# Subtracting the row maximum of the attention scores on VectorE instead of TensorE, in the two 16-head phases of an eight-phase kernel

## Chip, cores, metric

One core of one Trainium2 chip. The metric is the device time of the whole kernel in microseconds (us), the median of the runs.

## The reference

The input x is 16 batches of 128 tokens with 128 features. Eight phases follow each other, each of the form x = x + tanh(gate) * f(norm(x)): four attentions in turn with four mixtures of experts or slots. Phases 4 and 6 are attentions of 16 heads with 8 features a head, between x and a second input (the context). Of phase 4, cut to what matters:

```
scores = einsum('bhqd,bhkd->bhqk', q, k) * scale
scores = where(mask == 0, -1e9, scores)
attn   = softmax(scores)                  # the maximum of a row is subtracted before exp
out    = einsum('bhqk,bhkd->bhqd', attn, v)
```

Phase 6 has no mask. Heads 0 to 7 work on all 128 tokens; heads 8 to 15 on every second one, and their result is interpolated back to 128.

## The kernel before

X stays in SBUF for all phases. A group is four batches (512 columns), and each phase does groups 0 to 3. Each engine has its own instruction list, written out by hand in one function per engine and phase; the order on an engine is the order in its list, and semaphores tie the engines together.

In phases 4 and 6 a group is 16 units (`NU`), numbered t = 0 to 15: a unit is one batch and four heads (a = t // 4 tells which four). Its scores fill a PSUM tile `SC[u % 2]` of 128 x 512; in phase 6 the units of a >= 2 have half the width (64 x 256). Phase 4 starts the tile with a product that adds the mask. There are two buffers each for scores (`SC`), exponentials (`es`, SBUF), turned exponentials (`PT` in PSUM, `pt` in SBUF) and results (`PV`).

`heads_pe` runs one step n per unit: `score(n)`, `shift(n-1)`, then the work of the group that falls to this step (transposes of the next group's normalised rows at t = 0, `next_rows`; projection of queries at 3; heads turned at 7; output product at 8; keys at 9; result at 11; values at 13), then `turn(n-2)` (transposes of the exponentials) and `weigh(n-3)` (product with the values), and at some steps `back_pe`. `heads_dve` takes, unit by unit, the row maximum of each head (L1733, into `mxh`), and after it the small jobs of that step: the low part of queries and keys, the division, the statistics behind unit 8, the finish of X behind unit 12, the copy of the values behind 14, and the normalisation of the next group's rows (L1722), two tiles behind unit 14 and two behind 15. `heads_act` takes the exponential of a unit (L1610), then copies the turned exponentials of the one before (L1620). `heads_pool` multiplies the keys with a head mask (L1687), four products to each a.

Shift: TensorE adds, with the matrix `minus_r` (minus the identity), the maxima `mxh` spread over each head's columns onto the scores in PSUM (L1486). The exponential waits for it (`shift_mm`), and `score(u)` waits until the exponential of unit u-2 has read the buffer (`heads_es_ready`).

Of the kernel before, what the change touches and what calls it, by code (L numbers as in the profile page):

```python
# [19 lines left out]
F32R = mybir.dt.float32r  # L20
ALU = mybir.AluOpType
ACT = mybir.ActivationFunctionType
AX = mybir.AxisListType

P = 128
# [11 lines left out]
HEAD_TILES = 4  # L37
# [100 lines left out]
def build(nc, small_d, const_d, constb_d, x_d, ctx_d, mask_d, moe_d, out_d, wrow_d):  # L138
    with ExitStack() as ctx:
        def sb(name, shape, dt=F32):  # L140
            return ctx.enter_context(nc.sbuf_tensor(name, shape, dt))
# [9 lines left out]
        def sem(name):  # L151
            if name not in sems:
                sems[name] = ctx.enter_context(nc.semaphore(name))
            return sems[name]
# [26 lines left out]
        ident = K("ident")  # L181
# [321 lines left out]
        def setup_dve(dve, st):  # L503
            v = nc.vector
            dve.wait_ge(sem("weights_loaded"), 16)
            dve.wait_ge(sem("const_rest_loaded"), 16)
            dve.wait_ge(sem("small_loaded"), 16)
            st.add(v.memset(mean_w[:], 1.0 / SLOTS))
            st.settle()
            v.tensor_scalar(slots[:], S("slot_init"), S("slot_scale"), None, ALU.mult).then_inc(sem("setup_slots"), 1)  # L510
            yield
            dve.wait_ge(sem("setup_mm"), 1)
            for k, w in enumerate((wqh, wkc, wvc, wvo)):
                st.add(v.tensor_copy(w[:], T[:, k * P:(k + 1) * P]))
            st.settle()
            v.engine_nop().then_inc(sem("setup_read"), 1)
            yield
            dve.wait_ge(sem("setup_mm"), 2)
            for k, b in enumerate(("qb", "kb", "vb", "bo4", "bo5", "bo6")):
                st.add(v.tensor_tensor(bcols[:, k:k + 1], T[:, k:k + 1], S(b), ALU.add))  # L520
            st.add(v.tensor_copy(hs_t[:], T[:, SLOTS:2 * SLOTS]))
            st.add(v.tensor_copy(mean_t[:], T[:, 2 * SLOTS:2 * SLOTS + 1]))
            st.settle()
            st.add(v.tensor_copy(bias2_in[0][:], bcols[:, 2:3].to_broadcast([P, P])))
            st.add(v.tensor_copy(bias2_in[1][:], S("ob").to_broadcast([P, P])))
            st.settle()
            v.engine_nop().then_inc(sem("setup_read"), 1)
            yield
            st.add(v.tensor_tensor(brz[:], S("bih", 0, 2), S("bhh", 0, 2), ALU.add))
            st.settle()  # L530
            dve.wait_ge(sem("setup_mm"), 3)
            st.add(v.tensor_tensor(b1x[:], T[0:SLOT_HID, 0:1], S("b1"), ALU.add))
            for c in range(2):
                st.add(v.tensor_scalar(gh_rz[:, c, :], T[:, SLOTS * (c + 1):SLOTS * (c + 2)],
                                       brz[:, c:c + 1], None, ALU.add))
            st.add(v.tensor_scalar(gh_n[:], T[:, 3 * SLOTS:4 * SLOTS], S("bhh", 2, 3), None, ALU.add))
            st.add(v.tensor_scalar(bias2[:], T[:, 2 * P:3 * P], tgate[:, 2:3], None, ALU.mult))
            st.settle()
            v.engine_nop().then_inc(sem("setup_read"), 1)
            yield  # L540
            for p, k in ((4, 3), (5, 4), (6, 5)):
                st.add(v.tensor_tensor(ybias[:, p:p + 1], bcols[:, k:k + 1], tgate[:, p:p + 1], ALU.mult))
            yield
            st.add(v.tensor_scalar(minus_r[:], ident, -1.0, None, ALU.mult))
            st.add(v.tensor_scalar(mtmp[:], mask_i[:], 0, None, ALU.is_equal))
            st.settle()
            st.add(v.tensor_scalar(maskb[:], mtmp[:].unsqueeze(1).to_broadcast([P, GB, P]), MASKED, None, ALU.mult))
            yield
            st.add(v.tensor_scalar(rtau[:], S("tau"), -1.0, None, ALU.mult))
            st.settle()  # L550
            st.add(v.tensor_tensor(rtau[:], rtau[:], S("tau"), ALU.max))
            st.settle()
            st.add(v.tensor_scalar(rtau[:], rtau[:], 0.1, None, ALU.add))
            st.settle()
            st.add(v.reciprocal(rtau[:], rtau[:]))
            yield
            st.add(v.memset(vh[0][:], 0.0))
            yield
            st.add(v.memset(vc[0][:], 0.0))
            st.settle()  # L560
            st.add(v.memset(vh[0][:, :, DK], 1.0))
            for k in range(2):
                st.add(v.memset(vc[0][k * HALF:(k + 1) * HALF, :, k * VW + DK], 1.0))
            st.settle()
            v.engine_nop().then_inc(sem("setup_done"), 1)
# [18 lines left out]
        for p, m in MOE.items():  # L584
# [5 lines left out]
                w=sb(f"w{p}", [P, GB, E]), tot=sb(f"tot{p}", [P, GB]), rec=sb(f"rec{p}", [P, GB]),  # L590
# [111 lines left out]
        class Stream:  # L702
# [43 lines left out]
            pe={1: ("k",), 2: ("v",), 4: ("xt",), 5: ("q",), 6: ("score",), 10: ("turn",), 11: ("av",), 12: ("out",)},  # L746
            act={1: ("k",), 4: ("xt",), 5: ("q",), 7: ("exp",), 10: ("turn",)},
            dve={0: ("stats",), 2: ("v",), 3: ("apply",), 6: ("max",), 8: ("norm",), 11: ("add_q",), 12: ("update",)},
# [520 lines left out]
        SC, PT, PV = B[0:2], B[2:4], B[4:6]  # L1269
# [5 lines left out]
        es = [area4.at_tile(13 + i, [P, TG]) for i in range(2)]  # L1275
# [6 lines left out]


        vc = [sb(f"vc{h}", [P, GB * HEADS // 4, 2 * VW]) for h in range(2)]
        mxh = [sb(f"mxh{i}", [P, HEAD_TILES], F32R) for i in range(2)]
        minus_r = sb("minus_r", [P, P], F32R)
        rden = sb("rden", [P, GB * HEAD_TILES])
        SCALEH = float(DK) ** -0.5
        QUADS = HEADS // HEAD_TILES
# [1 line left out]
        NALL = NG * NU  # L1291
# [14 lines left out]
        def unit(p, u):  # L1306

            g, t = divmod(u, NU)
            a, j = divmod(t, GB)
            return g, a, j, width(p, a)  # L1310
# [150 lines left out]
        def heads_pe(pe, p):  # L1461
            s0, e, eq, eu = runs(p)
            mm = nc.tensor.matmul
            pe.wait_ge(sem("constb_loaded"), 16)

            def score(u):
                g, a, j, w = unit(p, u)
                q = QUADS * g + a
                if j == 0:
                    pe.wait_ge(sem("heads_k_each"), eq + q + 1)  # L1470
                    pe.wait_ge(sem(f"heads_q{a}"), 16 * COPIES * (e + g + 1))
                if u >= 2:
                    pe.wait_ge(sem("heads_es_ready"), eu + u - 1)
                elif p == 4:
                    pe.wait_ge(sem("sg_ready"), len(STREAMS[0].chunks) - 1 + u)
                cols = slice(j * P, (j + 1) * P, P // w)
                out = SC[u % 2][0:w, 0:4 * w].rearrange("p (i k) -> p i k", i=HEAD_TILES)
                if p == 4:
                    mm(SC[u % 2][:], identb, maskb[:].rearrange("p a k -> p (a k)"), start=True, stop=False)  # L1479
                mm(out, qh[a][:, cols], k_each[a % 2][:, :, cols], start=(p == 6), stop=True)\  # L1480
                    .then_inc(sem("heads_score_mm"), 1)

            def shift(u):
                w = unit(p, u)[3]
                pe.wait_ge(sem("max_ready"), eu + u + 1)
                mm(SC[u % 2][0:w, 0:4 * w].rearrange("p (i k) -> p i k", i=HEAD_TILES), minus_r[0:w, 0:w],  # L1486
                   mxh[u % 2][0:w, :].unsqueeze(2).to_broadcast([w, HEAD_TILES, w]),
                   start=False, stop=True, skip_group_check=True).then_inc(sem("shift_mm"), 1)

            def turn(u):  # L1490
                w = unit(p, u)[3]
# [49 lines left out]
            for n in range(NALL + 3):  # L1541
                g, t = divmod(n, NU)
                if n < NALL:
                    score(n)
                if 0 <= n - 1 < NALL:
                    shift(n - 1)
                if g < NG and t == ROWS[g]:
                    next_rows(g)
                if g + 1 < NG and t == QUERY[g]:
# [38 lines left out]
        def heads_act(act, p):  # L1588
            s0, e, eq, eu = runs(p)
            for n in range(NALL + 3):  # L1590
# [13 lines left out]
                    result_act(act, 3, s0 - 1)  # L1604
                if n < NALL:
                    w = unit(p, n)[3]
                    act.wait_ge(sem("shift_mm"), eu + n + 1)
                    if n >= 2:
                        act.wait_ge(sem("heads_pt_mm"), eu + n - 1)
                    nc.scalar.activation(es[n % 2][0:w, 0:4 * w], SC[n % 2][0:w, 0:4 * w], ACT.Exp,  # L1610
                                         scale=SCALEH).then_inc(sem("heads_es_ready"), 1)
                u = n - 1
                if 0 <= u < NALL:
                    w = unit(p, u)[3]
# [100 lines left out]
        def heads_dve(dve, st, p):  # L1715
            s0, e, eq, eu = runs(p)
# [10 lines left out]
            for n in range(NALL):  # L1727
                g, t = divmod(n, NU)
                if t == 0:
                    st.restart()  # L1730
                w = unit(p, n)[3]
                dve.wait_ge(sem("heads_score_mm"), eu + n + 1)
                v.tensor_reduce(mxh[n % 2][0:w, :], SC[n % 2][0:w, 0:4 * w].rearrange("p (i k) -> p i k", i=4),  # L1733
                                AX.X, ALU.max).then_inc(sem("max_ready"), 1)
                if g + 1 < NG:
                    if t == QUERY[g] + 1:
                        compact_dve(dve, p, g + 1, "q")
# [514 lines left out]
```

## Time and profile before

| | us |
|---|---|
| median of 3 runs | 946.91 |
| lowest, highest | 945.11, 950.92 |
| profiled execution | 948.42 |
| its span, first to last instruction | 946.60 |

| engine | busy us | share of span |
|---|---|---|
| TensorE, products | 860.0 | 91% |
| VectorE | 526.4 | 56% |
| GpSimd | 470.4 | 50% |
| ScalarE | 408.7 | 43% |

The mean granted clock of TensorE is 0.939 of its full speed. Phase 4 runs from about 393 to 530 us of the span and phase 6 from about 622 to 765. Busy times are sums over instructions; products overlap in TensorE's pipeline, so the distance from start to start tells its pace better than their durations.

### The profile page before, as it was taken

To read this page: it belongs to the slowest core of one execution; us is meant where nothing else is said; L and a number is where in the kernel's file an instruction comes from. 1 tells how busy PE (TensorE), PEld (TensorE's weight loads), DVE (VectorE), ACT (ScalarE), POOL (GpSimd) and SP (SyncE) were. 2 spreads that over 40 slices of the span, in tenths; PEclk is the share of its full clock that TensorE was granted. 3 is DMA by queue.
4 is the path that set the end of the run, shared out by engine and by line. 5 is a ranking of instruction groups with operands and counts; after the bars stand their busy time and mean duration, and the time that the engine had idled before them with its cause. 6 is when DMAs were issued, how large, how long until landed. Compare 5 with 4: busy or idle time off the path is not lost.

```text
span 946.6 us, 13568 instructions
## 1 busy us (share of the span) xinstructions
PE 860.0 (91%) x4427; PEld 584.5 (62%) x4427; DVE 526.4 (56%) x1444; ACT 408.7 (43%) x729; POOL 470.4 (50%) x449
## 2 busy tenths in 40 slices
PE   5999999988999999989999866787988998799998
PEld 5866666656666666556666554654555666566664
DVE  6767464856655643546554574845455455474532
ACT  2334454535352423356667633253644653244231
POOL 5666656575736465726445030533244207555553
PEclk8999999999999999999999975588999999899999
DMA  8202201243131433223211120022122005223251
GB/s 306 92 2 89 79 12 57 89 141 101 45 115 64 135 101 106 77 49 82 68 47 44 42 101 6 17 68 68 45 73 63 23 4 178 88 94 125 63 162 57
DMA packets 44726, 75.29 MB, mean 80 GB/s; under 512 B 8976, under 2 KB 9360, under 8 KB 44528
## 3 DMA queue, kind: packets, MB, share of 16 engines
q1 hardware_dynamic: 44512, 74.42, 25.6%
q8 instruction: 36, 0.59, 0.3%
q14 instruction: 34, 0.28, 0.1%
q10 hardware_dynamic: 144, 0.01, 0.0%
HBM read 56.11 MB, written 1.51 MB: 61 GB/s over the span
## 4 chain that ended last, share of the span: by engine, by line
PE 55%; DVE 10%; ACT 4%; issue 2%; POOL 0%; DMA 0%; SPq 0%; ACTq 0%; another core or an unknown queue 0%; DVEq 0%; POOLq 0%
PE Y L947 11%; PE B L874 6%; PE B L872 6%; PE B L873 5%; PE B L1499 4%; PE B L1516 3%; PE B L1480 3%; PE B L1486 2%; DVE xhat L1722 2%; PE T L1325 2%; PE Y L1388 2%; PE B L1479 1%; PE Y L1459 1%; DVE mxh L1733 1%; DVE shared_r L1341 1%
## 5 line engine op out<-in xcount | busy, mean ns | idle before, releaser
L1187 POOL TENSOR_TENSOR shared<-shared,bcs 128x512 f32<-128x512 f32 x192 | 247.8, 1295 | 200.4 <-DVE shared L1224 181.7
L1224 DVE TENSOR_TENSOR shared<-shared,B 128x512 f32<-128x512 f32 x204 | 139.6, 686 | 210.0 <-PE B L874 163.5
L1073 ACT ACTIVATE shared<-B 128x512 f32<-128x512 f32 x204 | 121.8, 599 | 285.8 <-PE B L874 282.7
L947 PE MATMUL Y<-shared,down_lo 128*128 128x512 f32 x408 | 209.8, 600 | 0.0
L1687 POOL TENSOR_TENSOR shared_r<-shared_r,const 128x512 fp32r<-128x512 f32 (+1 forms) x128 | 115.5, 935 | 119.5 <-DMA shared_r<-shared_r 60.1
L1733 DVE TENSOR_REDUCE mxh<-B 128x4 fp32r<-128x512 f32 (+1 forms) x128 | 79.1, 620 | 116.5 <-PE B L1480 116.5
L1610 ACT ACTIVATE shared<-B 128x512 f32<-128x512 f32 (+1 forms) x128 | 69.7, 545 | 74.1 <-PE B L1486 72.9
L947 PEld LDWEIGHTS Y<-shared,down_lo 128*128 128x128 f32 x408 | 72.9, 191 | 21.2 <-issue 9.5
L1620 ACT COPY shared<-B 128x512 f32<-128x512 f32 (+1 forms) x128 | 64.7, 505 | 48.8 <-PE B L1499 48.6
L872 PE MATMUL B<-shared_r,gate_hi 128*128 128x512 f32 x102 | 80.9, 794 | 0.0
L872 PE MATMUL B<-x_lo,gate_hi 128*128 128x512 f32 x102 | 77.7, 762 | 0.4 <-ACT shared L1073 0.4
L1480 PE MATMUL B<-shared_r 128*128 128x512 f32 (+1 forms) x128 | 69.6, 546 | 5.0 <-POOL shared_r L1687 2.2
L1499 PE MATMUL B<-const,shared 128*128 128x128 f32 x448 | 73.7, 283 | 0.0
L1499 PEld LDWEIGHTS B<-const,shared 128*128 128x128 f32 x448 | 56.7, 146 | 20.3 <-issue 9.3
L1486 PE MATMUL B<-mxh,minus_r 128*128 128x512 f32 (+1 forms) x128 | 49.6, 387 | 5.2 <-DVE mxh L1733 5.2
L872 PE MATMUL B<-x_lo,up_hi 128*128 128x512 f32 x102 | 41.4, 406 | 1.0 <-DVE shared L1224 1.0
L1516 PE MATMUL B<-shared,vh 128*32 128x128 f32 x768 | 41.1, 286 | 0.3 <-ACT shared L1620 0.3
L874 PE MATMUL B<-x_hi,gate_lo_r 128*128 128x512 f32 x102 | 41.3, 405 | 0.0
L873 PE MATMUL B<-x_hi,gate_hi 128*128 128x512 f32 x102 | 41.1, 403 | 0.0
L874 PE MATMUL B<-x_hi,up_lo_r 128*128 128x512 f32 x102 | 41.0, 402 | 0.0
L873 PE MATMUL B<-x_hi,up_hi 128*128 128x512 f32 x102 | 41.0, 402 | 0.0
L872 PE MATMUL B<-shared_r,up_hi 128*128 128x512 f32 x102 | 40.3, 395 | 0.0
(298 smaller groups left out, 1527.0 us busy)
## 6 DMA issues: line engine op xcount, KB each, us to landing
bcs<-wrow SPq DMA_DIRECT2D x96, 256.0 KB, 3.5
shared_r<-shared_r SPq DMA_DIRECT2D x256, 64.0 KB, 2.0
bcs<-wrow SPq DMA_DIRECT2D x128, 128.0 KB, 2.9
gate_lo<-in_moe SPq DMA_DIRECT2D x9, 256.0 KB, 5.6
up_lo<-in_moe SPq DMA_DIRECT2D x9, 256.0 KB, 5.7
down_lo<-in_moe SPq DMA_DIRECT2D x9, 256.0 KB, 6.5
small<-in_small SPq DMA_DIRECT2D x1, 1372.5 KB, 11.8
X<-in_x SPq DMA_DIRECT2D x4, 256.0 KB, 5.4
```

What stands on the lines that cost most here:

```text
L872: nc.tensor.matmul(out, w_hi[w][:, cols], lo, start=start, stop=False)
L873: nc.tensor.matmul(out, w_hi[w][:, cols], hi, start=False, stop=False)
L874: return nc.tensor.matmul(out, w_lo[w][:, cols], hi, start=False, stop=stop)
L947: nc.tensor.matmul(Y[:], w_raw[2][:, at:at + P], hid[(n0 + c) % HIDDEN], start=(i == 0), stop=(i == m["NC"] - 1))\
L1073: nc.scalar.activation(sg[(n0 + n) % ACTIVE], B[n % GATES][:], ACT.Silu).then_inc(sem("sg_ready"), 1)
L1187: gp.tensor_tensor(hid[(n0 + n) % HIDDEN], hid[(n0 + n) % HIDDEN], bcs[(PLACE.k0[p] + r // m["PER"]) % BROADCAST], ALU.mult)\
L1224: nc.vector.tensor_tensor(hid[(n0 + n) % HIDDEN], sg[(n0 + n) % ACTIVE], up[:], ALU.mult)\
L1480: mm(out, qh[a][:, cols], k_each[a % 2][:, :, cols], start=(p == 6), stop=True)\
L1499: ins = nc.tensor.transpose(PT[u % 2][:, c], es[u % 2][:, c], ident)
L1610: nc.scalar.activation(es[n % 2][0:w, 0:4 * w], SC[n % 2][0:w, 0:4 * w], ACT.Exp, scale=SCALEH).then_inc(sem("heads_es_ready"), 1)
L1687: ins = nc.gpsimd.tensor_tensor(k_each[a % 2][:, i, cols], kh[a % 2][:, cols].bitcast(F32), K("rowmask")[:, i:i + 1].to_broadcast([P, TG * ...
L1733: v.tensor_reduce(mxh[n % 2][0:w, :], SC[n % 2][0:w, 0:4 * w].rearrange("p (i k) -> p i k", i=4), AX.X, ALU.max).then_inc(sem("max_ready"), 1)
```

## The change

VectorE now does two operations per unit: the maximum from PSUM as before, and then a `tensor_tensor` that subtracts the maxima, spread over each head's columns, from the scores in PSUM and writes the result to `es` in SBUF. ScalarE exponentiates `es` in place. TensorE's shift and the matrix `minus_r` are gone. The score buffer is free after the subtraction (semaphore `shifted_heads`) and no longer after the exponential. The wait for the turn of unit n-2, which frees `es`, moves from ScalarE to VectorE, between the maximum and the subtraction.

```diff
-            st.add(v.tensor_scalar(minus_r[:], ident, -1.0, None, ALU.mult))
...
-        mxh = [sb(f"mxh{i}", [P, HEAD_TILES], F32R) for i in range(2)]
-        minus_r = sb("minus_r", [P, P], F32R)
+        mxh = [sb(f"mxh{i}", [P, HEAD_TILES]) for i in range(2)]
...
                 if u >= 2:
-                    pe.wait_ge(sem("heads_es_ready"), eu + u - 1)
+                    pe.wait_ge(sem("shifted_heads"), eu + u - 1)
...
-            def shift(u):
-                w = unit(p, u)[3]
-                pe.wait_ge(sem("max_ready"), eu + u + 1)
-                mm(SC[u % 2][0:w, 0:4 * w].rearrange("p (i k) -> p i k", i=HEAD_TILES), minus_r[0:w, 0:w],
-                   mxh[u % 2][0:w, :].unsqueeze(2).to_broadcast([w, HEAD_TILES, w]),
-                   start=False, stop=True, skip_group_check=True).then_inc(sem("shift_mm"), 1)
...
-                if 0 <= n - 1 < NALL:
-                    shift(n - 1)
...
-                    act.wait_ge(sem("shift_mm"), eu + n + 1)
-                    if n >= 2:
-                        act.wait_ge(sem("heads_pt_mm"), eu + n - 1)
-                    nc.scalar.activation(es[n % 2][0:w, 0:4 * w], SC[n % 2][0:w, 0:4 * w], ACT.Exp,
+                    act.wait_ge(sem("shifted_heads"), eu + n + 1)
+                    nc.scalar.activation(es[n % 2][0:w, 0:4 * w], es[n % 2][0:w, 0:4 * w], ACT.Exp,
                                          scale=SCALEH).then_inc(sem("heads_es_ready"), 1)
...
-                v.tensor_reduce(mxh[n % 2][0:w, :], SC[n % 2][0:w, 0:4 * w].rearrange("p (i k) -> p i k", i=4),
-                                AX.X, ALU.max).then_inc(sem("max_ready"), 1)
+                scores = SC[n % 2][0:w, 0:4 * w].rearrange("p (i k) -> p i k", i=HEAD_TILES)
+                v.tensor_reduce(mxh[n % 2][0:w, :], scores, AX.X, ALU.max).then_inc(sem("max_ready"), 1)
+                if n >= 2:
+                    dve.wait_ge(sem("heads_pt_mm"), eu + n - 1)
+                dve.wait_ge(sem("max_ready"), eu + n + 1)
+                v.tensor_tensor(es[n % 2][0:w, 0:4 * w].rearrange("p (i k) -> p i k", i=HEAD_TILES), scores,
+                                mxh[n % 2][0:w, :].unsqueeze(2).to_broadcast([w, HEAD_TILES, w]), ALU.subtract)\
+                    .then_inc(sem("shifted_heads"), 1)
```

## Rows read from the trace of the kernel before

**Rows 1.** The page: chain of waits by engine, and the costliest groups.

```profile
PE 55%; DVE 10%; ACT 4%; issue 2%; POOL 0%; DMA 0%; SPq 0%; ACTq 0%; another core or an unknown queue 0%; DVEq 0%; POOLq 0%
...
L1486 PE MATMUL B<-mxh,minus_r 128*128 128x512 f32 (+1 forms) x128 | 49.6, 387 | 5.2 <-DVE mxh L1733 5.2
```

**Rows 2.** Windows, one group each: PE, PEld, DVE, ACT, POOL; clock, DMA.

```profile
462.00:496.00 34.00, 32.30 (x284) 21.68 (x282) 18.44 (x41) 22.40 (x42) 17.02 (x18) 1.00 0.26 63
690.00:725.00 35.00, 31.44 (x231) 19.74 (x230) 18.12 (x45) 18.24 (x41) 13.71 (x17) 0.95 0.26 63
```

**Rows 3.** Timeline, phase 4, a plain unit: start, duration, engine, line, operation.

```profile
469.73 0.39 PE L1479 MATMUL B<-maskb,constb 128*128 128x512 bf16 x1
...
470.19 0.38 PE L1486 MATMUL B<-mxh,minus_r 128*128 128x512 f32 x1
...
470.39 0.69 DVE L1733 TENSOR_REDUCE mxh<-B 128x4 fp32r<-128x512 f32 x1 [0.38 <-PE B L1480]
470.40 0.60 PE L1499 MATMUL B<-const,shared 128*128 128x128 f32 x4
...
471.29 0.39 PE L1479 MATMUL B<-maskb,constb 128*128 128x512 bf16 x1
```

**Rows 4.** Timeline, phase 4, end of a group (units 14, 15 and 0).

```profile
462.39 0.69 DVE L1733 TENSOR_REDUCE mxh<-B 128x4 fp32r<-128x512 f32 x1 [1.21 <-PE B L1480]
...
462.99 0.68 DVE L1370 COPY vh<-T 128x512 f32<-128x512 f32 x1
...
463.59 0.59 DVE L1722 TENSOR_SCALAR xhat<-X,mv,rstd 128x128 f32<-128x128 f32 x2
...
464.06 4.04 POOL L1687 TENSOR_TENSOR shared_r<-shared_r,const 128x512 fp32r<-128x512 f32 x4 [0.34 <-PE B L1480]
464.10 0.68 DVE L1733 TENSOR_REDUCE mxh<-B 128x4 fp32r<-128x512 f32 x1
...
464.70 1.48 DVE L1722 TENSOR_SCALAR xhat<-X,mv,rstd 128x128 f32<-128x128 f32 x2
...
466.33 0.63 PE L1528 MATMUL T<-const,xhat 128*128 128x128 f32 x4 [0.60 <-DVE xhat L1722]
```

**Rows 5.** Timeline, phase 6, a unit of half width.

```profile
692.06 0.32 PE L1486 MATMUL B<-mxh,minus_r 64*64 64x256 f32 x1
692.17 0.42 DVE L1733 TENSOR_REDUCE mxh<-B 64x4 fp32r<-64x256 f32 x1 [1.93 <-PE B L1480]
...
692.31 0.44 PE L1499 MATMUL B<-const,shared 128*128 128x128 f32 x2
```

**Rows 6.** Line view by form, VectorE (min/median/max) and ScalarE (busy, mean).

```profile
L1224 DVE TENSOR_TENSOR shared<-shared,B x204: 673/687/691, 31.8 to 934.0; 128x512 f32<-128x512 f32 x102
...
L1610 ACT ACTIVATE shared<-B 128x512 f32<-128x512 f32 x96 | 57.7, 601 | 53.4 <-PE B L1486 52.6
...
L1892 ACT ACTIVATE shared<-shared 128x512 f32<-128x512 f32 x4 | 2.5, 630 | 7.0 <-DVE shared L1975 7.0
```

**Rows 7.** Timeline, phase 4, VectorE: two operations, the second needs the first.

```profile
469.43 0.25 DVE L1405 RECIPROCAL rden<-Y 128x16 f32<-128x16 f32 x1
...
469.71 0.29 DVE L1408 TENSOR_TENSOR shared<-Y,rden 128x128 f32<-128x128 f32 x1
```

**Rows 8.** Timeline, phase 4: X's finish on VectorE, next values on TensorE.

```profile
458.49 0.68 DVE L252 TENSOR_TENSOR X<-X,T 128x512 f32<-128x512 f32 x1
...
459.95 1.05 PE L1347 MATMUL T<-small,CT 128*128 128x128 f32 x8
```

**Rows 9.** Phase 6: timeline of TensorE, then the window behind it.

```profile
661.35 1.09 PE L1528 MATMUL T<-const,xhat 128*128 128x128 f32 x4 [1.42 <-DVE xhat L1722]
662.23 0.64 PE L1499 MATMUL B<-const,shared 128*128 128x128 f32 x2
...
661.00:667.00 6.00, 5.65 (x25) 4.20 (x26) 2.48 (x6) 1.73 (x5) 2.12 (x3) 0.50 0.44 108
```

**Rows 10.** Timeline, phase 4: statistics behind unit 8 (their first part).

```profile
482.18 0.86 DVE L234 BATCH_NORM_STATS2 stats<-X 128x6 f32<-128x128 f32 x4
```

## The prediction

> **What bounds the kernel now.** I read the page's chain first. TensorE holds 55% of it, VectorE 10%, and the product that the change removes is one of the larger groups: 128 products in phases 4 and 6, 387 ns in mean [rows 1]. The windows come next: in a group of sixteen units of phase 4 TensorE is busy 32.3 of 34 us, VectorE 18.4 and ScalarE 22.4; in one of phase 6 TensorE is busy 31.4 of 35 us at a mean clock of 0.95, VectorE 18.1 [rows 2]. So TensorE sets the pace and VectorE is a little over half full. The timeline of one plain unit shows the pace [rows 3]: mask product to mask product takes 471.29 - 469.73 = 1.56 us. Of this 0.46 goes to the mask and score products, 0.21 to the shift (470.19 to 470.40, although its row says 0.38, because products overlap in the pipeline), and 0.89 to the turning and weighing. VectorE needs its 0.69 reduce and then waits. The last view is the stretch at a group's end, where VectorE has the next rows to normalise: TensorE stands 0.60 us there until they come [rows 4].
>
> **What is removed.** Per full unit TensorE loses 0.21 us of pace, per half-width unit of phase 6 0.25 (692.06 to 692.31) [rows 3, 5]. That is 96 x 0.21 + 32 x 0.25 = 28 us if TensorE alone counted. The one preparatory multiplication with -1 in phase 1 also goes; it lies among VectorE work that TensorE does not wait for at each step, and I count nothing (at most its half microsecond). ScalarE's wait on the turn moves to VectorE; the result type of the reduce changes nothing in its length.
>
> **What is added.** One subtraction per unit on VectorE. The trace has no such operation of 512 columns. The nearest row is the product of a PSUM tile and an SBUF tile of 512 columns: 673 to 691 ns over 204 instances [rows 6]. One of 128 columns with its second input spread in the same way took 0.29 [rows 7]; from there to 0.69 it is 0.40 us for 384 more columns, about a column per nanosecond, so spreading costs nothing visible. I take 0.69; the bounds are 0.67 and 0.69. It must follow its own reduce. A dependent pair shows what that costs: the reciprocal starts at 469.43 and takes 0.25, its product starts at 469.71, so a gap of 0.03 [rows 7]. An independent successor starts 0.60 after a reduce of 0.69 (462.39 to 462.99) [rows 4]. VectorE's share of a plain unit therefore grows from 0.60 to 0.72 + 0.60 = 1.32 us, and TensorE's falls to 1.56 - 0.21 = 1.35. They are even: a plain unit can save its 0.21, but VectorE then has nothing in hand. Over a group VectorE's busy time becomes 18.4 + 16 x 0.69 = 29.5 us of about 34 [rows 2].
>
> The loop over a score buffer stays inside two units: score issue to reduce 0.66 (469.73 to 470.39), 0.72, 0.69 and 0.08 to TensorE make 2.15, against 2 x 1.35 = 2.70. The slack of 0.55 covers only small jobs between units. The new wait for the turn stands ahead of the subtraction; behind it on VectorE's queue are the next reduce, and the small jobs for which TensorE waits. In plain units the turn (0.46 + 0.53 + about 0.1 after the mask product) comes before the reduce ends; where a projection stands ahead of the turn it holds the subtraction.
>
> ScalarE reads SBUF in place of PSUM. The rows have 601 ns for the exponential from PSUM and 630 ns for another function from SBUF with the same shape [rows 6], so 0 to +0.03 per unit, on an engine with a third of its time free: nothing. The Trainium skill (VectorE: DVE Perf Modes, section on the TRN2 errata) gives ScalarE 224 fixed cycles for SBUF input and 172 for PSUM input; by it the step would be an estimated 0.04 us, and the sum the same.
>
> **Where the saving goes.** I walked one group of phase 4 step by step with these durations: each start is the later of the engine's own queue and what it waits for. With the mask product of unit 1 at 0, the walk has that of unit 4 at 4.9, of unit 8 at 11.2, of unit 12 at 21.1, of unit 14 at 25.9 and of the next unit 1 at 34.0.
>
> From unit 1 to unit 14, thirteen shifts save 2.8 us. VectorE's small jobs stand behind the subtraction now. The finish of X started 1.46 us before the products that need it (458.49, 459.95) [rows 8]; it starts 0.72 later in its unit while TensorE is earlier, so TensorE stands some 0.8 us there. The transposition behind the low part of the keys loses 0.3. I get 1.7 us net saving (bounds 1.0 and 2.8).
>
> From unit 14 to the next group's unit 1, VectorE is the path: reduce, values, two normalisations, reduce, two normalisations, transposes; 462.39 to 466.33, 3.94 us [rows 4]. Two subtractions add 2 x 0.72 = 1.44, and VectorE comes to unit 14 0.2 late. The first pair of normalisations took 0.51 (463.59 to 464.10) and the second 1.40 (464.70 to 466.10); GpSimd's four products started at 464.06 [rows 4]. Moved later, both pairs lie beside GpSimd: up to +0.9. So +1.6 to +2.5 us, taken as 2.1; TensorE's stand goes from 0.60 to about 3 us. The Trainium skill (SBUF — State Buffer, section on the two separate sides) says that VectorE in its two-port mode and GpSimd hold one port pair by turns, the other blocked; by that rule, which these pairs bear out, the upper end holds, +0.4 us per group over my term.
>
> Phase 4 has four of the first kind, three of the second, and the normalisation at its start, which comes behind three subtractions (+1.5 by the same 0.72, less TensorE's gain): -6.8 + 6.3 + 1.5 = +1.0, less 0.4 for the last two units: +0.6. In phase 6 the half units need only 0.42 for a reduce [rows 5], so a subtraction adds about 0.11 + 0.33 = 0.44; the same walk gives +0.9 to +1.3 at each end of a group and 1.0 saved inside one (the upsampled heads pass TensorE, VectorE and TensorE in turn, each now behind a subtraction), with its start about even: 3 x 1.1 - 4 x 1.0 = -0.7.
>
> **The clock.** In phase 6 TensorE stood 1.42 us before the transposes at 661.35, and the granted clock was 0.50 (1.2 GHz) over the 6 us from 661 to 667 [rows 9]; the same four transposes took 1.09 us there and 0.63 in phase 4 [rows 4, 9]. TensorE was busy 5.65 of these 6 us, so the fall costs at most half of that, 2.8 us; as part of it is weight loads and waits that do not halve, I take two thirds, 1.9 (bounds 1.0 and 2.8). In the group of phase 4 the clock is 1.00 [rows 2], with a stand of 0.60 [rows 4]. With a stand of 3 us I expect the half clock behind each of its three group ends: 3 x 1.9 = 5.7 us. Phase 6 has that loss already; for longer stands I add an estimated 0.4 to each of three, 1.2 in all, with the bounds 0 and 1.9 for each.
>
> **Sum.** 0.6 - 0.7 + 5.7 + 1.2 = +6.8 us. On the profiled execution, 948.42 us (946.60 of span and 1.82 around it), this is 955.2. That execution lies 1.5 above the median, so from 946.91 I forecast 953.7.
>
> **Rivals.**
> TensorE stays the bound: all or half of the 28 us comes through, 919 to 935 us. For it speaks TensorE's 32.3 us of 34; against it the stand behind the normalisation, which is VectorE's already, and the even 1.32 and 1.35. 0.08.
> The clock holds: terms as above without the fall, or the fall hidden by slack on both sides, 947 (944 to 950). Against it speaks the fall behind 1.42 us in phase 6. 0.22.
> VectorE falls behind inside the group: one mechanism, the jobs between units (the statistics behind unit 8, 0.86 us for their first part alone [rows 10], low part, division) push the following score beyond its 0.55 slack and TensorE's stands at units 8, 11 and 13, which I put at 0.8 to 0.9, grow. It decides once one of them is as long as the 1.42 us behind which the clock fell [rows 9]. One more fall in each of the eight groups at 1.3 us net is +10: 964 (958 to 972). 0.27.
> My forecast, 949 to 958: 0.43. That the change does not do what it says has little room, the product is gone and the subtraction is there.
>
> **Range and chances.** A change under 1% (9.5 us) can't be told from none here. Leaving out the fastest rival and the far part of the slowest, the range is 944 to 966. Faster by over 1% is the first rival, 0.08. Slower by over 1% begins at 956.4: about 0.15 of my own case and the third rival, 0.15 x 0.43 = 0.06, and 0.27, so 0.33. Within 1%: 0.59.
>
> **What would show it.** Right: no 128 shift rows; subtractions of 0.69 us, some 0.72 behind their reduce; plain units of phase 4 at about 1.35; VectorE busy near 29 of 34 us; the row of waits for the normalisation grown to about 3 us at each end of a group, and a granted clock of 0.5 behind it in phase 4. Wrong: TensorE's periods in phase 4 shorter by over 2 us, or clock 1.00 in spite of the stand; a subtraction over 0.8; or stands over 1 us at the score products inside a group, which is the slow rival.

## The result and the profile after

The changed kernel takes 960.02 us in the median of 4 runs (954.98 to 962.75), the kernel before 946.01 (944.48 to 950.92) beside it. The ratio is 1.0133 with a 95% interval of 1.0076 to 1.0190: 1.3% slower. The profiled execution took 959.57 us, with a span of 957.8 and a mean clock of 0.923 in place of 0.939.

The page shows what moved. First the chain of waits by engine, then the groups of the subtraction and the exponential (busy us and mean ns of one; then the engine's idle time before them and what ended most of it):

```profile
PE 46%; DVE 18%; ACT 5%; issue 3%; POOL 0%; DMA 0%; SPq 0%; DVEq 0%; ACTq 0%; another core or an unknown queue 0%; POOLq 0%
...
L1725 DVE TENSOR_TENSOR shared<-B,mxh 128x512 f32<-128x512 f32 (+1 forms) x128 | 79.8, 623 | 49.9 <-PE B L1490 41.4
L1597 ACT ACTIVATE shared<-shared 128x512 f32<-128x512 f32 (+1 forms) x128 | 74.2, 580 | 61.7 <-DVE shared L1725 59.7
```

The chain was 55% TensorE and 10% VectorE [rows 1]; nine points went away on TensorE and eight came on VectorE. The subtraction is one of the costliest groups of VectorE, and it waited 41.4 us for TensorE's turns (L1490). In windows of the same kind and with the same columns as [rows 2] (busy time of PE, PEld, DVE, ACT, POOL, then the granted clock, the DMA share and GB/s):

```profile
462.00:496.00 34.00, 28.63 (x246) 17.89 (x244) 26.47 (x52) 20.80 (x38) 17.16 (x17) 0.95 0.24 59
692.00:727.00 35.00, 26.87 (x182) 17.49 (x183) 23.69 (x51) 15.64 (x36) 12.69 (x16) 0.80 0.25 61
```

TensorE's busy time in the group of phase 4 fell from 32.3 to 28.6 us and VectorE's rose from 18.4 to 26.5, but the window holds less of a group now. The clock fell from 1.00 to 0.95 there and from 0.95 to 0.80 in phase 6. The subtraction by its line (min/median/max ns of all shapes; then how long VectorE stood before it for the turn, and how often):

```profile
L1725 DVE TENSOR_TENSOR shared<-B,mxh x128: 416/692/694, 393.1 to 773.7; 128x512 f32<-128x512 f32 x96, 64x256 f32<-64x256 f32 x32
...
  PE B L1490: 41.4, 45
```

From the first to the last score product of a phase, the two profiled executions have 134.9 us before and 145.1 after in phase 4, and 136.7 and 142.4 in phase 6. All else together took 4.7 us less (675.0 and 670.3 us), and its code is the same but for one small multiplication in phase 1. In the traces of the fourteen kernels of this document these stretches took 666.9 to 676.5 us, with the clock at its half level for 65 to 92 us of them, and the long ones mostly have more of it (89 us before, 71 after). So the 4.7 us are scatter between executions.

Inside phase 4, this is the time from a unit's score product to the next one's, for the third of the four groups (us; step 0 is from unit 0 to unit 1, and unit 1 to unit 14 are the thirteen steps 1 to 13):

```
step           0    1    2    3    4    5    6    7    8    9   10   11   12   13   14   15   sum
before      3.27 1.57 1.56 2.43 2.05 1.57 1.57 2.00 3.22 2.42 2.05 2.78 2.05 2.45 1.57 1.60  34.1
after       6.28 2.39 1.35 2.20 1.83 1.35 1.48 1.96 3.88 2.20 1.83 3.21 1.83 3.03 1.34 1.35  37.5
turn first  6.95 1.72 1.35 2.21 1.83 1.35 1.40 2.04 3.37 2.21 1.82 2.29 1.82 2.49 1.34 1.38  35.6
norm early  2.38 1.35 1.35 2.20 1.83 1.35 1.53 1.96 3.88 2.20 1.82 3.21 1.83 3.54 1.77 1.96  34.2
both        2.45 1.35 1.35 2.21 1.83 1.35 1.44 2.04 3.36 2.21 1.83 2.29 1.83 2.99 1.79 1.96  32.3
```

(The last three lines are experiments 3, 4 and 7 below.) A plain step went from 1.56 to 1.35, as the shift's 0.21 said. Step 0 went from 3.27 to 6.28 and step 1 from 1.57 to 2.39, and steps 8, 11 and 13 grew by 0.66, 0.43 and 0.58. The end of that group in the timeline (start, duration, engine, line), which answers to [rows 4]:

```profile
504.27 0.68 DVE L1721 TENSOR_REDUCE mxh<-B 128x4 f32<-128x512 f32 x1
...
505.06 0.69 DVE L1725 TENSOR_TENSOR shared<-B,mxh 128x512 f32<-128x512 f32 x1
...
505.54 4.04 POOL L1674 TENSOR_TENSOR shared_r<-shared_r,const 128x512 fp32r<-128x512 f32 x4 [0.45 <-PE B L1478]
505.66 0.68 DVE L1368 COPY vh<-T 128x512 f32<-128x512 f32 x1
...
506.26 1.40 DVE L1709 TENSOR_SCALAR xhat<-X,mv,rstd 128x128 f32<-128x128 f32 x2
...
507.58 0.68 DVE L1721 TENSOR_REDUCE mxh<-B 128x4 f32<-128x512 f32 x1
...
508.36 0.69 DVE L1725 TENSOR_TENSOR shared<-B,mxh 128x512 f32<-128x512 f32 x1
508.97 0.94 DVE L1709 TENSOR_SCALAR xhat<-X,mv,rstd 128x128 f32<-128x128 f32 x2
...
510.06 0.63 PE L1519 MATMUL T<-const,xhat 128*128 128x128 f32 x4 [3.33 <-DVE xhat L1709]
...
511.16 0.69 DVE L1725 TENSOR_TENSOR shared<-B,mxh 128x512 f32<-128x512 f32 x1 [0.65 <-PE B L1490]
...
512.40 0.99 PE L1478 MATMUL B<-shared_r 128*128 128x512 f32 x1
```

Reduce at 504.27, subtraction at 505.06 and 508.36, two pairs of normalisations at 506.26 and 508.97, transposes at 510.06: TensorE stood 3.33 us where it had stood 0.60. Everything in these 5.8 us is VectorE's. Then the clock (columns as in the windows above, of which the third from the end is the clock), ahead of the stand and behind it:

```profile
488.00:505.00 17.00, 13.83 (x123) 8.88 (x123) 12.70 (x29) 10.94 (x20) 7.24 (x8) 1.00 0.23 57
509.00:516.00 7.00, 5.94 (x48) 4.15 (x48) 4.59 (x10) 3.57 (x7) 0.58 (x1) 0.76 0.30 74
```

It was 1.00 until the stand and 0.76 in mean over the 7 us from 509, in which the stand ends; the score product at 512.40 took 0.99 in place of 0.58. In phase 4 the clock was at its half level for 20.5 us from the first to the last score product, behind each of the three group ends and once in the first group; before, for none. In phase 6 it was 55 us in place of 27.

The last stretch of interest is step 8. First its stand in the kernel before, then the changed kernel:

```profile
482.27 1.13 PE L1459 MATMUL Y<-shared,small 128*128 128x512 f32 x2 [0.52 <-ACT shared L1454]
```

```profile
487.34 0.63 ACT L1597 ACTIVATE shared<-shared 128x512 f32<-128x512 f32 x1 [0.78 <-DVE shared L1725]
...
487.46 0.38 PE L1477 MATMUL B<-maskb,constb 128*128 128x512 bf16 x1
...
488.35 0.59 ACT L1395 COPY shared<-B 128x512 f32<-128x512 f32 x1
...
488.82 0.60 ACT L1452 COPY shared<-T 128x512 f32<-128x512 f32 x1
...
489.48 1.12 PE L1457 MATMUL Y<-shared,small 128*128 128x512 f32 x2 [1.41 <-ACT shared L1452]
...
491.07 0.69 DVE L1725 TENSOR_TENSOR shared<-B,mxh 128x512 f32<-128x512 f32 x1 [1.77 <-PE B L1490]
...
491.68 0.86 DVE L234 BATCH_NORM_STATS2 stats<-X 128x6 f32<-128x128 f32 x4
```

ScalarE takes the exponential of unit 6 at 487.34, when VectorE has delivered it; the copies that TensorE waits for stand behind it, so the output product starts at 489.48 with 1.41 us of stand, where it was 0.52 before. TensorE's turn of unit 6 is issued behind that product. The subtraction of unit 8 needs that turn, and starts at 491.07; the statistics, which need nothing, are behind it on VectorE's queue. VectorE, the fuller engine now, stands idle 1.77 us here for a buffer.

### The profile page after: what moved, and what is told of

Same layout as the page of the kernel before. It is cut to its first block, busy times and chain, and to the rows that moved or that the text cites. A ratio compares the mean times of both kernels' runs of the same rounds, so it can differ in the third digit from the quotient of the medians.

```text
span 957.8 us, 13439 instructions
## 1 busy us (share of the span) xinstructions
PE 839.0 (88%) x4299; PEld 566.9 (59%) x4299; DVE 600.4 (63%) x1571; ACT 410.5 (43%) x729; POOL 470.2 (49%) x449
## 4 chain that ended last, share of the span: by engine, by line
PE 46%; DVE 18%; ACT 5%; issue 3%; POOL 0%; DMA 0%; SPq 0%; DVEq 0%; ACTq 0%; another core or an unknown queue 0%; POOLq 0%
PE Y L946 11%; PE B L873 5%; PE B L871 5%; PE B L872 5%; PE B L1490 4%; DVE shared L1725 3%; DVE xhat L1709 2%; DVE mxh L1721 2%; PE B L1507 2%; PE B L1478 2%; PE T L1323 1%; DVE shared_r L1339 1%; PE Y L1386 1%; ACT shared_r L1333 1%; DVE stats L234 1%
## 5 line engine op out<-in xcount | busy, mean ns | idle before, releaser
L1725 DVE TENSOR_TENSOR shared<-B,mxh 128x512 f32<-128x512 f32 (+1 forms) x128 | 79.8, 623 | 49.9 <-PE B L1490 41.4
L1597 ACT ACTIVATE shared<-shared 128x512 f32<-128x512 f32 (+1 forms) x128 | 74.2, 580 | 61.7 <-DVE shared L1725 59.7
L1721 DVE TENSOR_REDUCE mxh<-B 128x4 f32<-128x512 f32 (+1 forms) x128 | 78.8, 616 | 22.4 <-PE B L1478 21.7
L1490 PE MATMUL B<-const,shared 128*128 128x128 f32 x448 | 80.2, 301 | 1.4 <-ACT shared L1597 1.2
L1478 PE MATMUL B<-shared_r 128*128 128x512 f32 (+1 forms) x128 | 74.0, 580 | 6.1 <-POOL shared_r L1674 2.7
L1490 PEld LDWEIGHTS B<-const,shared 128*128 128x128 f32 x448 | 62.2, 156 | 22.5 <-issue 10.5
L1507 PE MATMUL B<-shared,vh 128*32 128x128 f32 x768 | 43.8, 303 | 0.3 <-ACT shared L1607 0.3
```

Of the source, the lines that this page charges most:

```text
L1490: ins = nc.tensor.transpose(PT[u % 2][:, c], es[u % 2][:, c], ident)
L1721: v.tensor_reduce(mxh[n % 2][0:w, :], scores, AX.X, ALU.max).then_inc(sem("max_ready"), 1)
L1725: v.tensor_tensor(es[n % 2][0:w, 0:4 * w].rearrange("p (i k) -> p i k", i=HEAD_TILES), scores, mxh[n % 2][0:w, :].unsqueeze(2).to_broadcas ...
```

## The experiments

In all of them the kernel before ran on the same chip, and the ratios are against it.

**1. Phase 4 alone.** `shift` and the exponential from PSUM stay in phase 6; the subtraction is made where `p == 4`.

```diff
-                if 0 <= n - 1 < NALL:
+                if 0 <= n - 1 < NALL and not by_dve(p, n - 1):    # by_dve: p == 4
                     shift(n - 1)
```

> The subtraction is on VectorE in phase 4 only; phase 6 keeps the product on TensorE. In the changed kernel phase 4 is 10.2 us longer than before and phase 6 5.6 (from first to last score product), the rest 4.7 shorter, which I take for scatter. If both phases lose on their own, this kernel lies 8 to 11 us above before. If the loss of phase 4 is mostly scatter of one execution and the forecast's terms hold, it lies 6 above. If only phase 6 really loses (its clock falls for 55 us instead of 27), it lies within 3 of before.

Measured: 957.31 us, ratio 1.0103 (1.0064 to 1.0142). The loss of phase 4 is real and is about 10 us (6 to 13 by the interval).

**2. Four buffers for the exponentials.**

```diff
-        es = [area4.at_tile(13 + i, [P, TG]) for i in range(2)]
+        es = [area4.at_tile(i, [P, TG]) for i in (13, 14, 3, 4)]
...
-                if n >= 2:
-                    dve.wait_ge(sem("heads_pt_mm"), eu + n - 1)
+                if n >= 4:
+                    dve.wait_ge(sem("heads_pt_mm"), eu + n - 3)
```

> The changed kernel with four buffers for the exponentials, so that the subtraction of unit n waits for the turn of unit n-4 instead of n-2. Theory 'new wait' (the subtraction waits for the turn behind TensorE's group work: 41.4 us of such waits in the profile): the stands in front of the output product at unit 8 (1.4 us), the result at 11 (1.2) and the rows at unit 0 (3.3) shrink by about 0.7, 0.6 and 1 in each group, about 12 us in all with a fall of the clock less: 947 to 950. Rival 'chain' (the two subtractions between the last units and the normalisation are what counts, the waits are time VectorE has to spare): only what VectorE is late by at unit 14, 0.2 us a group, comes back: 957 to 960.

Measured: 953.4 us, ratio 1.0073 (1.0046 to 1.0100). It lies between the theories, 0.6% better than the change; the two intervals overlap, so a gain is likely and not shown. The waits of the window 428 to 530, in the changed kernel and then here (waiting line, releaser, us in total, times, longest):

```profile
DVE shared L1725 <- PE B L1490: 13.9, 16, 1.8
...
PE T L1519 <- DVE xhat L1709: 9.7, 3, 3.3
...
PE Y L1457 <- ACT shared L1452: 3.9, 3, 1.4
```

```profile
PE T L1519 <- DVE xhat L1709: 9.7, 3, 3.3
...
PE Y L1457 <- ACT shared L1452: 3.9, 3, 1.4
```

The subtraction's waits for the turn (13.9 us in that window) are gone, no row of them is left, yet the stands for the normalised rows (9.7) and for the heads (3.9) are what they were. In the third group step 11 lost 0.5 us and step 13 0.2, and step 8 nothing (3.88 in both). So the new wait alone is at most a smaller part of the loss.

**3. Turn first.** TensorE's turn of unit n-2 comes ahead of the group's work of its step.

```diff
+                if 0 <= n - 2 < NALL:
+                    turn(n - 2)
                 if g < NG and t == ROWS[g]:
                     next_rows(g)
...
-                if 0 <= n - 2 < NALL:
-                    turn(n - 2)
                 if 0 <= n - 3 < NALL:
                     weigh(n - 3)
```

> The changed kernel, with TensorE's turn of unit n-2 put ahead of the group's work of that step (rows, projections, result) instead of behind it. Theory 'new wait': VectorE's subtraction is released earlier by the 0.4 to 0.9 us of that work and by TensorE's stand in front of it, gain 6 to 12 us: 948 to 954. Rival 'chain': no gain, 957 to 962, since the transposes of the rows wait for the normalisation as before, and what stands ahead of them moves behind.

Measured: 937.8 us, ratio 0.9911 (0.9885 to 0.9936), far better than either theory had it. The waits in the same window:

```profile
PE T L1519 <- DVE xhat L1709: 9.7, 3, 3.4
...
PE Y L1457 <- ACT shared L1452: 2.2, 3, 0.8
...
DVE shared L1725 <- PE B L1490: 0.3, 2, 0.2
```

The wait for the turn is gone and the stand for the heads fell from 3.9 to 2.2; steps 8, 11 and 13 in the table lost 0.5, 0.9 and 0.5. The turn also comes ahead of ScalarE's copy and of `weigh`, which four buffers do not help; that the gain comes this way is not shown by itself, but control 8 has it without the subtraction. The stand for the rows, 9.7, is untouched.

**4. Early normalisation.**

```diff
-                if t == 14 and g < NG - 1:
+                if t == 11 and g < NG - 1:
                     apply(s0 + g + 2, (0, 1))
-                if t == 15 and g < NG - 1:
+                if t == 12 and g < NG - 1:
                     apply(s0 + g + 2, (2, 3))
```

> The changed kernel with the normalisation of the next rows moved from behind units 14 and 15 to behind units 11 and 12. Its data are ready behind unit 9 (statistics behind unit 8, GpSimd's power 1 us). Theory 'chain': TensorE's stand of 3.3 us (phase 4) and some 4 us (phase 6) at each of the six group ends goes, and the falls of the clock behind it: 6 x 3 us and 6 x 1.9, less what the same work costs where it now stands (up to 1.9 us each): 935 to 942, below before. Theory 'new wait': the stand becomes one somewhere else, 952 to 960.

Measured: 939.43 us, ratio 0.9929 (0.9900 to 0.9957). The waits:

```profile
DVE shared L1725 <- PE B L1490: 8.4, 8, 1.8
...
PE Y L1457 <- ACT shared L1452: 3.9, 3, 1.4
PE T L1345 <- DVE X L252: 3.4, 3, 1.3
```

The stand for the normalised rows has no row any more, and step 0 went from 6.28 to 2.38, step 1 from 2.39 to 1.35. What comes late now is the finish of X (3.4 us in three stands of step 13). The chain theory holds for the ends of the groups. Control 6 asks whether the gain belongs to the change.

**5. Fill.** Twelve idle products in TensorE's stand at the end of a group, six times in the kernel; nothing reads their results.

```diff
+                for _ in range(12 if g > 0 else 0):
+                    mm(T[:], identb, maskb[:].rearrange("p a k -> p (a k)"), start=True, stop=True)
                 pe.wait_ge(sem("xhat_ready"), s + 2)
```

> The changed kernel with twelve idle products of 512 columns (mask product's operands, into the free transposition tile) between the values' copy and the wait for the normalised rows at unit 0 of groups 1 to 3, in both phases; they give results that nothing reads. At full clock they take 12 x 0.21 = 2.6 us of a stand of 3.3 to 4. Theory 'clock' (forecast: each fall costs 1.9 us at the six group ends): the falls behind unit 0 go, 6 x 1.0 to 1.9 us come back: 948 to 954. Rival 'the fall lies in slack': same time as the changed kernel, 957 to 961. If the fill outlasts the stand, it is slower by at most 1 us a group end.

Measured: 949.58 us, ratio 1.0029 (1.0009 to 1.0050), so 1.0% or some 10 us better than the change, with more work on TensorE. Its timeline, then a window behind the stand:

```profile
504.21 2.76 PE L1518 MATMUL T<-maskb,constb 128*128 128x512 bf16 x12
507.60 0.66 PE L1521 MATMUL T<-const,xhat 128*128 128x128 f32 x4 [0.62 <-DVE xhat L1711]
```

```profile
509.00:515.00 6.00, 5.94 (x63) 3.82 (x60) 4.95 (x10) 4.61 (x9) 2.07 (x3) 1.00 0.18 44
```

The stand is work with 0.62 us of waiting left, and the clock stays at 1.00 behind it, where it had been 0.76. TensorE's path is no shorter here, only the clock is kept up. That is so at four of the six places. At the first group end of each phase the fill ran at the half clock and outlasted the stand:

```profile
431.58 4.05 PE L1518 MATMUL T<-maskb,constb 128*128 128x512 bf16 x12 [2.45 <-DVE vh L1368]
```

Against the trace of the changed kernel, the steps behind the stand are 1.6 us shorter at each of the last two group ends of phase 4 and some 3 us at those of phase 6, and 1.0 and 0.6 us longer at the two first ones: 8 us in all. The times have 10 us (3 to 17 by the ends of both intervals). Not all of it is the change's loss, since the kernel before has the half clock behind its group ends of phase 6 too; the fill in the kernel before was not measured.

**6. and 8. Controls: each move on the kernel before.** The edits are those of 4 and 3, with the product still on TensorE.

> Control: the kernel before, with the normalisation moved to behind units 11 and 12 in the same way as in e4. If the move's gain of 20 us in the changed kernel came from the chain that the subtractions made longer, little is to be had here: TensorE stood 0.6 us at three group ends of phase 4 and 1.4 with a fall of the clock in phase 6, so 3 x 0.6 + 3 x (1.4 + 1.0 to 1.9) = 9 to 12 us at most, 934 to 943. If the move is good in itself, as much as 20.

Measured: 938.87 us, ratio 0.9909 (0.9877 to 0.9941).

> Control: the kernel before, with the turn ahead of the group's work as in e3. If e3's gain came from releasing VectorE's subtraction, there is nothing here: 943 to 950. If the order is good in itself (the turned exponentials reach ScalarE earlier), up to 8 us: 938.

Measured: 939.98 us, ratio 0.9918 (0.9885 to 0.9950).

Both moves are good without the change, so the gains of 3 and 4 are not a repair of its loss alone. In the kernel before, step 8 lost 0.80 by the turn (3.22 to 2.42) and step 11 0.44. With one move each, the two places for the subtraction are even: 0.9911 against 0.9918, 0.9929 against 0.9909.

**7. and 9. Both moves, with the subtraction on VectorE and with the product on TensorE.**

> The changed kernel with both moves, turn first (e3) and early normalisation (e4). If the two causes are apart (e3 took about 8 us out of the inside of the groups and the rest at their ends, e4 only at the ends), their gains add up in part: 925 to 932. If they relieve the same lateness of VectorE, it ends at 935 to 940, no better than each alone.

Measured: 917.18 us, ratio 0.9666 (0.9625 to 0.9707).

> Control for e7: the kernel before with both moves (turn first, early normalisation). e7 is 0.967 of before. If the subtraction on VectorE pays once nothing stands in VectorE's way, this kernel lies above e7: the two moves alone gave 0.991 and 0.992, together 0.980 to 0.984 (927 to 931 us), and e7 is then 1.3 to 1.7% faster than it by the shifts that TensorE no longer makes (28 us at most, less what VectorE's small jobs take of it). Rival: both moves together are worth 3% with the product on TensorE too, this kernel lies at 915 to 919 and the subtraction is worth nothing in any schedule.

Measured: 934.25 us, ratio 0.9850 (0.9807 to 0.9893).

One of the six executions of 9 took 923.41 us and the others 932.48 to 937.81, hence its wide interval. The quotient 0.9666 / 0.9850 is 0.981, about 0.975 to 0.987 by the two intervals: with both moves the subtraction is worth 1.9%. It is the same edit that costs 1.3% without them. VectorE has little left in a group of phase 4 of that kernel:

```profile
463.00:495.00 32.00, 29.83 (x261) 18.40 (x266) 28.78 (x58) 22.32 (x41) 16.86 (x17) 1.00 0.27 66
```

It is busy 28.8 of 32 us.

**10. and 11. A part of the units back to TensorE.** Experiment 7 with `by_dve` as in 1, true but for the units named: 6, 11, 12 and 13 in the one, 10 to 14 in the other.

> e7, but units 6, 11, 12 and 13 of each group keep the product on TensorE (VectorE only takes their maximum). In e7 VectorE is busy 28.8 of 32.3 us in a group of phase 4 and TensorE's steps 8 and 11 to 15 are 3.3 us longer than their work. If VectorE is e7's bound there, TensorE gives 4 x 0.21 and wins back 1.5 to 2.5 us a group: net 5 to 12 us faster than e7, 905 to 912. If the stands are waits for single results (finish of X, output of the heads through ScalarE), TensorE's 0.84 us a group is lost: 2 to 7 us slower than e7.

Measured: 910.6 us, ratio 0.9643 (0.9617 to 0.9669).

> e7, but units 10 to 14 of each group keep the product on TensorE. As e10 with one more product and none at unit 6, so the stand at step 8 stays (1.1 us in phase 4): if VectorE's lateness is the bound, 2 to 8 us faster than e7; otherwise 3 to 8 slower.

Measured: 915.84 us, ratio 0.9676 (0.9655 to 0.9698).

The first is the fastest of all, 3.6% under the kernel before; against 7 its interval overlaps, so 0.2% is not shown, and neither of the two gains that were expected (5 to 12 us and 2 to 8 us) came in the ratios. In its third group of phase 4 step 8 took 2.40 in place of 3.36, step 13 2.45 in place of 2.99 and step 15 1.35 in place of 1.96; step 7 took 2.73 in place of 2.04. The row of TensorE's stand for the heads, 2.2 us in 7, is gone there. So VectorE's lateness at unit 6 made the stand of step 8. The second choice left step 8 at 3.36; its third group took 31.1 us in place of 32.3, but the whole kernel shows no gain.

**12. Phase 6 alone.** As 1, with `p == 6`.

> The counterpart of e1: the subtraction is on VectorE in phase 6 only, in the order of the changed kernel. e1 was 1.0103 of before and the changed kernel 1.0133. If the phases add up, this one is at 1.003 (0 to +6 us). If phase 6 loses as the trace of the changed kernel shows it (5.6 us longer, the half clock over 55 us in place of 27), it is at 1.006. If it lies under 1, the loss of the change is phase 4's alone.

Measured: 949.58 us, ratio 1.0010 (0.9985 to 1.0034). By the times phase 6 loses nothing that can be told, at most 3 us. The traces say more: phase 6 took 142.1 and 142.4 us in the two traces with the subtraction there in this order (12 and the changed kernel), and 136.7 and 137.2 in the two with the product (before and 1). In 12 the stretches outside phases 4 and 6 were 4.5 us shorter than in the trace of before, which is within their scatter given above. Whether phase 6 loses nothing or a few us stays open.

## Why the prediction came out as it did

The time lay in the range (944 to 966) and on the forecast side, but at +12.6 us where the sum said +6.8. The chance of 0.59 for "within 1%" went to the wrong side of a narrow line, though the interval (0.8% to 1.9%) holds both sides; slower by over 1% had 0.33. The 960.02 us lie outside my own case (949 to 958) and inside the third rival's (958 to 972), and one of the signs of being wrong came: stands of over 1 us inside a group (1.41 and 1.23). That the time stayed in the range is owed to the room left for that rival.

- *The subtraction's price*: 0.69 forecast, 0.692 in the median. Its distance behind the reduce was too small: 0.72 forecast from a short pair [rows 7], 0.79 measured (504.27 to 505.06). So VectorE's share of a plain unit is 0.79 + 0.60 = 1.39 and not 1.32, and slightly more than TensorE's 1.35.
- *The plain unit at 1.35 and VectorE near 29 us a group*: right, 1.35 in the table; a whole group of phase 4 has 28.7 to 29.1 us of VectorE busy.
- *The end of a group*: right. From unit 14 to the next unit 1 it was +2.1 forecast, and 2.5 measured in the second and third groups (8.97 against 6.44), of which some 0.6 is the clock (step 0 took 5.71 in experiment 5, with the clock kept up, and 6.28 without). The stand of 3 us was 3.33. The upper end, for which both pairs of normalisations had to lie wholly beside GpSimd's products, was not reached: the first pair took 1.32 from start to start, the second, during which GpSimd ended, 0.87. Experiment 4 shows that the normalisation's place makes the stand.
- *The clock*: right in kind and in place, a fall behind each of the three group ends of phase 4. In size 1.9 us for each was forecast, and experiment 5 has 1.6 less at each of the last two. Not foreseen was a fall in the first group, behind a stand of 2.25 us: its steps 12 and 13 took 8.7 us, against 6.1 in the traces of experiments 1 and 5, whose clock did not fall there behind the same stand.
- *Inside the group*: the term that was mis-sized. I had -1.7 us from unit 1 to unit 14 in each of the four groups, and +1.5 once for the normalisation in the first. Measured in the trace they are +1.5, +0.8, +0.8 and -1.2 us. In the trace of experiment 5, whose clock held in these steps, they are -1.2, -0.2, -0.2 and -1.9. So the term missed by 1.5 us in each of the two middle groups and hardly in the fourth, which has no next group to prepare; the first came out 1.0 better than its two terms together. The step that failed is the cost of the waits there. The thirteen shifts give 2.7 us; of this the stand behind the finish of X (step 13) took the 0.8 that I had priced, the one behind the low part (step 11) 0.6 where I had 0.3, steps 6 and 7 together 0.3, and step 8 0.9, where my walk had TensorE's stand unchanged. There the exponential, late by VectorE, delays ScalarE's copies and so TensorE's product. Experiment 10 shows it: with unit 6 given back to TensorE, step 8 is 2.40 in place of 3.36. TensorE's turn and VectorE's next subtraction come late behind that product; experiment 2 shows that this last link costs step 8 nothing.
- *Phase 6*: -0.7 + 1.2 forecast, 0.1% measured (experiment 12). The time bears it out; the traces, with 5 us, do not. In the trace of the changed kernel TensorE stood 10.9 us there for the normalised rows, where it had stood 4.3, and the step with the half-width heads grew from 2.6 to 3.9 us, with a fall of the clock behind it in both middle groups.
- *The sum*: phase 4 was +6.3 in the forecast and +10.2 in the trace. The two middle groups make 3 us of the difference and the fall of the clock in the first group 2.6; other terms came out smaller. The rest of the miss lies in phase 6 or in the scatter, which the runs do not separate.
- *The rivals*: "TensorE stays the bound" is wrong for this order; with both moves made, some of TensorE's saving comes through (1.9%, about 18 us of the 28). "The clock holds" is refuted by the windows and by experiment 5. "VectorE falls behind inside the group" holds in part: the stands at 8 and 11 came to 1.41 and 1.23 us, from 0.52 and 0.58 before. The further falls of the clock that were its price did not come in the middle groups of phase 4: it is 1.00 from 488 to 505. But they came in three of the eight groups, once in the first group of phase 4 (above) and once in each of the two middle groups of phase 6. There the heads of half width pass TensorE, VectorE and TensorE in turn, and TensorE stood 2.04 and 1.69 us for VectorE. The first of these stands and the window behind it:

```profile
680.38 0.71 PE L1427 MATMUL T<-shared,const 128*128 128x128 f32 x4 [2.04 <-DVE shared L1406]
...
682.00:685.00 3.00, 2.81 (x17) 1.77 (x16) 1.54 (x4) 1.13 (x3) 2.34 (x4) 0.50 0.20 48
```

So this rival's mechanism is real too, in other places than the three that I had named.

What I did not see at all is that the order of TensorE's work was the larger thing: 1.5% lay in it before the change, and 4.7% after it.

## What to carry to other kernels

Work moved to an engine with half its time free is not hidden if a chain of small results that others wait for stands behind it on that engine: first move what is due late out of that chain (here the next rows' normalisation) and put what frees buffers ahead of optional work (here the turn). Judge such an edit together with the order of work around it: the same subtraction cost 1.3% in one order, nothing in two and gained 1.9% in the fourth. Where TensorE must stand for a few microseconds, price the half clock behind the stand as well; here it was 1.6 of the 3.4 us that a group end of phase 4 lost (steps 14, 15, 0 and 1).

## What the runs showed of the hardware beyond expectation

Idle products in a stand made the kernel faster, by about 1.0%: with 2.76 us of them in a stand, the granted clock was 1.00 over the 6 us from 509 to 515, while with a bare stand of 3.33 us it was 0.76 over the 7 us from 509. Where the clock had fallen already, at 431.58, the same twelve took 4.05 us, no longer fitted the stand and gained nothing.

The same stand does not always have the same clock behind it. In the first group of phase 4 TensorE stood 2.25 us in front of the transposes behind the low part of the keys, both in the changed kernel and in experiment 5, with the same code up to there. The windows behind it, the changed kernel first:

```profile
419.00:426.00 7.00, 6.07 (x36) 4.32 (x36) 3.94 (x8) 2.35 (x5) 0.88 (x1) 0.51 0.22 54
```

```profile
419.00:426.00 7.00, 4.54 (x41) 3.29 (x43) 5.62 (x11) 3.17 (x6) 1.58 (x2) 1.00 0.27 68
```

Stands of 1.41 and 1.23 us within 488 to 505, with work around them, left it at 1.00, though one of 1.42 us in phase 6 before had the half clock behind it [rows 9].

The exponential in place in SBUF took 0.63 us in place of 0.60 from PSUM (580 against 545 ns in the mean of both shapes), as the row of another function had said [rows 6].
